# L3's and L2's softmax passes rebuilt around one-hots that are flipped on the way in, and expert-stage scatters issued in runs of three

## What was changed

- `L3Max`: the one-hot that marks the edges outside a node is taken from a row of node places, which is read from DRAM and broadcast to 128 partitions eight tiles at a time; VectorE makes eight flipped one-hots by one comparison. ScalarE makes two of the four diagonals, VectorE the two others in one instruction, and TensorE spreads them with a matrix of ones. Buffers go from 4 to 12 (diagonals), 8 banks are used, and a gather waits until the field 12 tiles back is done.
- `L3Sum`: the flipped one-hots come in the same way; TensorE turns each back by a bf16 matmul with the identity, and ScalarE copies it out of the bank. Before, VectorE built the one-hot of every tile and TensorE transposed it in fp32. Row buffers go from 8 to 16.
- `L2Project` and `L2Max`: the projections stay in fp32; the gathered row shrinks from 386 to 257 fp32 words; z is formed two tiles at a time by fp32 matmuls (identity times the rows, the fp32 one-hot times the window); diagonals, field and maximum are made four tiles at a time. The three-part bf16 table for L2's sum pass is written to DRAM by the project stage.
- Expert stage of layer 0: the five side scatters of a tile are split into two runs, with waits on the hidden layer and on the output of earlier tiles ahead of them.

```diff
...
+            if self.shared and k >= 4:
+                g.wait_ge(*self.e_hid[1].n(k - 3))
             g.indirect_dma_start(out=self.xg[k % self.RX], out_offset=None, in_=K.tabA, in_offset=row_index(self.tix, k)).then_inc(*self.rows_in.up(k))
-            if self.side and k >= 2:
+            if self.shared and k >= 2:
+                self.side.edges.gpsimd(g, 2)
+                if k >= 6:
+                    g.wait_ge(*self.e_y.n(k - 5))
+                self.side.edges.gpsimd(g, 1)
+                self.side.source.gpsimd(g, 2)
...
+    def vector(self, v, g):
+        v.wait_ge(*self.row_in.n(g))
+        v.tensor_scalar(self.ohT[g % self.BUFS], self.row[g % 2], self.K.lane[:, 0:1], None, ALU.is_equal).then_inc(*self.made.up)
...
+        for k in range(NTE):
+            v.wait_ge(*self.z.n(k // 2 + 1))
+            if k >= 2:
+                v.wait_ge(*self.score.n(k - 1))
+            v.scalar_tensor_tensor(out=self.jk[k % 2], in0=K.bank[k // 2 % self.NZ][:, k % 2 * D:(k % 2 + 1) * D], scalar=0.0, in1=pr.wat8,
+                                   op0=ALU.max, op1=ALU.mult, accum_out=pr.Ecol[:, k:k + 1]).then_inc(*self.score.up)
+            if k % 4 == 3 or k == NTE - 1:
+                g = k // 4
+                n = self.size(g)
+                four = slice(4 * g, 4 * g + n)
+                v.wait_ge(*self.line.n(g + 1))
+                v.wait_ge(*self.score.n(k + 1))
+                v.tensor_tensor(pr.Ecol[:, four], pr.Ecol[:, four], self.lin[:, four], ALU.add).then_inc(*self.whole.up)
+                if g >= self.LR:
+                    self.highest(v, g - self.LR)
+                if g >= self.RD:
+                    v.wait_ge(*self.field.n(g - self.RD + 1))
+                v.wait_ge(*self.whole.n(g + 1))
+                v.tensor_tensor(self.dg[g % self.RD][:, 0:n * 128].rearrange("p (t e) -> p t e", e=128), K.ident.unsqueeze(1).broadcast_to([128, n, 128]),
+                                pr.Ecol[:, four].unsqueeze(2).broadcast_to([128, n, 128]), ALU.mult).then_inc(*self.spread.up)
+                if g >= self.LR:
+                    self.lowered(v, g - self.LR)
...
+    def lay(self, p, g):
+        K, n = self.K, self.size(g) * 128
+        b = K.bank[self.NZ + g % self.NF]
+        if g >= self.NF:
+            p.wait_ge(*self.expo.n(4 * (g - self.NF) + 4))
+        p.matmul(b[0:PT, 0:n], self.pr.outside[:, 0:PT], self.flip.halves(4 * g, self.size(g)), start=True, stop=False)
+        p.wait_ge(*self.spread.n(g + 1))
+        p.matmul(b[0:PT, 0:n], K.ones[:, 0:PT], self.dg[g % self.RD][:, 0:n], start=False, stop=True).then_inc(*self.field.up)
 
     def tensor(self, p):
-        K, pr, LF, flip = self.K, self.pr, self.LF, self.flip
-        at = Offsets(K, ENG.PE, pr.wi2[0], 24 * 2 * DP)
+        K, pr, flip = self.K, self.pr, self.flip
+        at = Offsets(K, ENG.PE, pr.wi2[0], 24 * D)
         self.locs.tensor(p)
         p.wait_ge(*self.locs.turned.all)
-        for k in range(NTE + LF):
-            if k < NTE:
-                off = at.at(k)
-                p.wait_ge(*flip.ready(k))
-                p.wait_ge(*self.got.n(k))
-                if k >= 4:
-                    p.wait_ge(*self.score.n(k - 3))
-                split_sum(K, p, K.bank[k % 4], flip.at(k), pr.ps, off, self.gb[k % 8], pr.identB).then_inc(*self.z.up)
-            if k >= LF:
-                j = k - LF
-                b = K.bank[4 + j % 4]
-                p.wait_ge(*self.spread.n(j + 1))
-                if j >= 4:
-                    p.wait_ge(*self.expo.n(j - 3))
-                p.matmul(b[:, 0:128], self.oh[j % 5], self.dg[j % 5], start=True, stop=False)
-                p.wait_ge(*self.hole.n(j + 1))
-                p.matmul(b[:, 0:128], self.no[j % 5], pr.bigI, start=False, stop=True).then_inc(*self.field.up)
+        for q in range(NP):
+            k, n = 2 * q, min(2, NTE - 2 * q)
+            z = K.bank[q % self.NZ]
+            offs = [at.at(k + i) for i in range(n)]
+            p.wait_ge(*flip.ready(k))
+            for i in range(n):
+                p.wait_ge(*self.got.n(k + i))
+            if q >= self.NZ:
+                p.wait_ge(*self.score.n(2 * (q - self.NZ) + 2))
+            p.matmul(z[:, 0:n * D].rearrange("p (t d) -> p t d", d=D), K.ident, self.rows(k, n)[:, :, 0:D], start=True, stop=False)
+            for i in range(n):
+                m = p.matmul(z[:, i * D:(i + 1) * D], flip.at(k + i)[0:PT, :], pr.ps[0:PT, bass.ds(offs[i], D)], start=False, stop=(i == n - 1))
+            m.then_inc(*self.z.up)
+            if (q % 2 == 1 or q == NP - 1) and q // 2 >= self.LF:
+                self.lay(p, q // 2 - self.LF)
+        for g in range(NG - self.LF, NG):
+            self.lay(p, g)
...
+    RG, RD, BANKS, AHEAD, BUFS = 16, 12, 8, 12, 3
...
+            if k >= self.AHEAD:
+                g.wait_ge(*self.field.n(k - self.AHEAD + 1))
...
+    def flip(self, v, q):
+        if q >= self.BUFS:
+            v.wait_ge(*self.field.n(8 * (q - self.BUFS) + 8))
+        v.wait_ge(*self.row_in.n(q))
+        v.tensor_scalar(self.ohT[q % self.BUFS], self.row[q % 2], self.pr.lane, None, ALU.is_equal).then_inc(*self.made.up)
+
+    def diagonals(self, k, h, n):
+        return self.dg[k % self.RD][:, h * 128:(h + n) * 128]
...
     def vector(self, v):
-        K, pr = self.K, self.pr
+        K, pr, L = self.K, self.pr, self.BANKS
         at = Offsets(K, ENG.DVE, pr.wi4, 24 * 4)
-        for i in range(3, NTE + 7):
-            if i < NTE + 3:
-                k = i - 3
-                if k >= 4:
-                    v.wait_ge(*self.field.n(k - 3))
-                v.tensor_scalar(self.oh[k % 4][:, 0:PT], K.iota[:, 0:PT], K.locD[:, k:k + 1], None, ALU.is_equal)
-                v.tensor_scalar(self.no[k % 4][:, 0:PT], K.iota[:, 0:PT], K.locD[:, k:k + 1], 1.0, ALU.is_equal, ALU.subtract).then_inc(*self.oneh.up)
-            if 6 <= i < NTE + 6:
-                k = i - 6
+        self.flip(v, 0)
+        for i in range(NTE + L + 1):
+            if i < NTE:
+                if i % 8 == 0 and i // 8 + 1 < self.n_g:
+                    self.flip(v, i // 8 + 1)
+                v.wait_ge(*self.got.n(i))
+                if i >= self.RD:
+                    v.wait_ge(*self.field.n(i - self.RD + 1))
+                v.tensor_tensor(self.diagonals(i, 2, 2).rearrange("p (h e) -> p h e", h=2), K.ident.unsqueeze(1).broadcast_to([128, 2, 128]),
+                                self.gb[i % self.RG][:, D + 2:D + 4].unsqueeze(2).broadcast_to([128, 2, 128]), ALU.mult).then_inc(*self.half.up)
+            if L <= i < NTE + L:
+                k = i - L
                 v.wait_ge(*self.field.n(k + 1))
                 if k >= 4:
                     v.wait_ge(*self.kept.n(k - 3))
-                v.tensor_reduce(self.tm[k % 4][0:PT, 0:4], K.bank[k % 4][0:PT, :].rearrange("p (h e) -> p h e", h=4), AXX, ALU.max).then_inc(*self.top.up)
-            if i >= 7:
-                k = i - 7
+                v.tensor_reduce(self.tm[k % 4][0:PT, 0:4], K.bank[k % L][0:PT, :].rearrange("p (h e) -> p h e", h=4), AXX, ALU.max).then_inc(*self.top.up)
...
+            if k >= self.RD:
+                a.wait_ge(*self.field.n(k - self.RD + 1))
             gb = self.gb[k % self.RG]
-            for h in range(4):
-                a.activation(self.dg[k % 4][:, h * 128:(h + 1) * 128], K.ident, ACT.Copy, scale=gb[:, D + h:D + h + 1])
+            for h in range(2):
+                a.activation(self.diagonals(k, h, 1), K.ident, ACT.Copy, scale=gb[:, D + h:D + h + 1])
             a.activation(pr.A1[:, 4 * k:4 * k + 4], gb[:, D:AW], ACT.Copy).then_inc(*self.spread.up)
 
     def tensor(self, p):
         K, pr = self.K, self.pr
         for k in range(NTE):
-            b = K.bank[k % 4]
-            p.wait_ge(*self.oneh.n(k + 1))
+            b = K.bank[k % self.BANKS][0:PT, :]
+            inside = self.ohT[k // 8 % self.BUFS][:, k % 8 * 128:k % 8 * 128 + 128]
+            p.wait_ge(*self.made.n(k // 8 + 1))
+            if k >= self.BANKS:
+                p.wait_ge(*self.top.n(k - self.BANKS + 1))
+            p.matmul(b.rearrange("p (h e) -> p h e", h=4), pr.outside[:, 0:PT], inside.unsqueeze(1).broadcast_to([128, 4, 128]), start=True, stop=False)
             p.wait_ge(*self.spread.n(k + 1))
-            if k >= 4:
-                p.wait_ge(*self.top.n(k - 3))
-            p.matmul(b[0:PT, :], self.oh[k % 4][:, 0:PT], self.dg[k % 4], start=True, stop=False)
-            p.matmul(b[0:PT, :], self.no[k % 4][:, 0:PT], pr.bigI4, start=False, stop=True).then_inc(*self.field.up)
+            p.wait_ge(*self.half.n(k + 1))
+            p.matmul(b, K.ones[:, 0:PT], self.dg[k % self.RD], start=False, stop=True).then_inc(*self.field.up)
...
-    GB, RO, RG = 8, 18, 8
+    GB, RO, RG, BUFS = 8, 18, 16, 3
...
+    def flip(self, v, q):
+        if q >= self.BUFS:
+            v.wait_ge(*self.picked.n(8 * (q - self.BUFS) + 8))
+        v.wait_ge(*self.row_in.n(q))
```

(159 more changed lines are left out.)

150 lines of the change are left out of this document (78 added, 72 removed).

## What the kernel has to compute

```python
# L2: one score per edge, softmax over the edges of one source node
z = proj_s[src] + proj_t[dst]
z = where(z >= 0, z, 0.2 * z)
e = z @ W_attn.T
m = segment_max(e, src)
alpha = exp(e - m[src]) / segment_sum(exp(e - m[src]), src)[src]
out = segment_sum(feature[src] * alpha, dst) @ W_fc.T + b_fc
# L3: four scores (heads) per edge, softmax over the edges of one destination node
e = leaky_relu(a1[src] + a2[dst], 0.2)
m = segment_max(e, dst)
ex = exp(e - m[dst])
out = elu(segment_sum(ft[src] * (ex / segment_sum(ex, dst)[dst]), dst))
```

## Where the time went without the edit

| what | value |
|---|---|
| median of 3 runs | 5902.25 us (5894.59 to 5907.85) |
| profiled execution, its own time | 5894.33 us |
| span of the profiled execution | 5892.5 us |
| PE busy | 4529.2 us (77%) |
| DVE busy | 3848.1 us (65%) |
| POOL busy | 3549.4 us (60%) |
| ACT busy | 2184.7 us (37%) |
| granted TensorE clock, mean | 0.828 |

### One profiled run, no edit

The page is one execution under the profiler, slowest core; times in us unless marked ns, Lnnn a source line. Parts: engine busy times, 40 slices in busy tenths (PEclk is TensorE's granted clock), DMA queues, the critical chain, the costliest instruction groups (busy, mean ns, idle before and its releaser), DMA issues. The chain is left out here.

```text
span 5892.5 us, 91947 instructions
## 1 busy us (share of the span) xinstructions
PE 4529.2 (77%) x21663; PEld 2965.2 (50%) x21663; DVE 3848.1 (65%) x14461; ACT 2184.7 (37%) x7603; POOL 3549.4 (60%) x3819
## 2 busy tenths in 40 slices
PE   4668876869976777669578858998597599988868
PEld 3333334758853334334366646666495333346636
DVE  9987643131036775543589998997425599988875
ACT  0000001223333333212456555554143499954431
POOL 3767776677747775575577747775024277756620
PEclk9975567979976667755799989999597799999978
DMA  1053336678736775023177648896374377754400
GB/s 54 25 151 102 105 105 190 221 247 259 247 125 204 205 206 138 19 79 100 42 207 197 184 119 277 288 292 179 125 211 131 90 212 210 211 143 139 143 21 22
DMA packets 526131, 916.93 MB, mean 156 GB/s; under 512 B 100305, under 2 KB 382880, under 8 KB 517168
## 3 DMA queue, kind: packets, MB, share of 16 engines
q0 software_dynamic: 170800, 477.35, 28.9%
q1 hardware_dynamic: 294378, 305.07, 16.7%
q10 hardware_dynamic: 60438, 128.64, 7.1%
HBM read 739.33 MB, written 171.37 MB: 155 GB/s over the span
## 5 line engine op out<-in xcount | busy, mean ns | idle before, releaser
L1011 PE MATMUL bank<-small 128*125 128x256 f32 x1660 | 817.0, 610 | 276.9 <-DVE small L978 183.5
L959 POOL DMA_INDIRECT small<-tabA,idxD x830 | 803.4, 968 | 275.7 <-issue 194.3
L1011 PEld LDWEIGHTS bank<-small 128*125 128x125 f32 x1660 | 368.5, 275 | 724.5 <-DVE small L978 371.9
L1376 DVE COPY small<-bank 128x256 f32<-128x256 f32 x176 | 74.8, 425 | 717.7 <-PE bank L1431 717.7
L2632 ACT ACTIVATE small<-cst,small 128x128 f32<-128x128 f32 x1660 | 523.5, 385 | 11.4 <-DMA small<-tabC,idxD 11.2
L2590 POOL DMA_INDIRECT small<-tabC,idxD x415 | 394.3, 950 | 219.8 <-issue 92.1
L793 POOL DMA_INDIRECT recs<-pkS,rowS x391 | 384.9, 984 | 230.2 <-issue 103.3
L2356 POOL DMA_INDIRECT big<-tabB,idxD x415 | 394.7, 951 | 183.4 <-issue 93.4
L990 DVE TENSOR_TENSOR big<-big,bank 125x256 f32 x830 | 347.1, 418 | 229.6 <-PE bank L1011 214.7
L2170 POOL DMA_INDIRECT small<-tabT,idxS x415 | 396.2, 955 | 143.3 <-issue 91.4
L2643 PE MATMUL bank<-small 128*125 128x512 f32 x830 | 455.4, 631 | 13.9 <-ACT big L2633 8.8
(11 more groups left out here) (468 smaller groups left out, 11212.5 us busy)
## 6 DMA issues: line engine op xcount, KB each, us to landing
small<-eaS SPq DMA_DIRECT2D x830, 128.0 KB
big<-in_L_w ACTq DMA_DIRECT2D x56, 1024.0 KB
eaS<-small SPq DMA_DIRECT2D x415, 128.0 KB
big<-in_L2f_w ACTq DMA_DIRECT2D x64, 512.0 KB
ytab<-small ACTq DMA_DIRECT2D x176, 128.0 KB
big<-rowsS SPq DMA_DIRECT2D x52, 256.0 KB
small<-rowsD SPq DMA_DIRECT2D x52, 256.0 KB
small<-tabA,idxD POOLq DMA_INDIRECT x830
```

Source lines behind the costliest of these rows:

```text
L959: g.indirect_dma_start(out=self.gb[k % self.RG], out_offset=None, in_=K.tabA, in_offset=row_index(K.idxD, k)).then_inc(*self.got.up(k))
L1011: p.matmul(self.K.bank[k % 4][0:PT, 0:D], self.oh[k % self.RO][:, 0:PT], self.gb[k % self.RG], start=True, stop=True).then_inc(*self.summe ...
```

## Measured

New time over old: 1.0278, so slower.

The kernel got slower: 6066.76 us (median of 8 runs, 6058.45 to 6079.73) against 5901.31 us for the kernel before on the same chip, a ratio of 1.0278 with a 95% interval of 1.026 to 1.0295. The profiled execution has a span of 6059.3 us, 166.8 us more than before.

A forecast was written before the change was run, and what follows sets the result against it. VectorE was taken to pace `L3Sum`, and GpSimd's gathers `L3Max` and `L2Max`. 5902 us less 83 us in `L3Sum` plus 5 us in `L2Max` gave about 5825 us, range 5785 to 5880 us.

The forecast's parts named there:

- The sum pass saves 83 us, at 0.75 us a tile: `L3Sum`: without the per-tile one-hot, a tile falls from 0.952 to 0.75 us; 415 x 0.20 is about 83 us.
- The gather passes keep their length: `L3Max` and `L2Max`: GpSimd's 415 gathers, 1.26 us each, hold both passes, so neither gets shorter.
- The allowance: `L2Max`: 5 us allowed for TensorE's fp32 work, which grows to 2560 moving columns for four tiles.
- The way to the slower side: `L2Max`: fp32 matmuls and bf16 field take 1.46 us a tile, adding 83 us; kernel about 5925 us; slower given 0.09.
- The expert stage counted as zero: Expert stage of layer 0: it keeps its transfers and GpSimd's count is the same, so zero change.

## Review

### Why the prediction was wrong

The forecast was 5825 us, 77 us under the 5902.25 us known then; the kernel got 165 us slower. The main cause is a transfer in L3's sum pass that is asked for too late: the row from which VectorE makes the one-hots of eight tiles. VectorE stood 2.9 us for it in the mean of a group (106.7 us before 37 comparisons), and with the request alone put eight tiles earlier the pass fell from 501.0 to 359.4 us and the kernel from 6066.76 to 5928.86 us.

- **The sum pass saves 83 us, at 0.75 us a tile.** This is the step that failed. It priced the new comparison at its 484 ns, 0.06 us a tile, and that price was right (489 ns). It left out that the comparison brings an input which has to be fetched, while the old one-hot read a tile that was there already, and it did not ask when the fetch is issued. The request waits for the sum of a tile, and VectorE needs the row right after it has added that same tile. In one group, from the issue at 5517.90 us to the comparison at 5521.88 us, pass 3.98 us, and VectorE stands through all of them. Over the whole pass it stood 144.1 us before its comparisons; with the earlier request it stood 0.0 us there, and the pass was 141.6 us shorter.
- **What the stands did further.** TensorE's granted clock was 0.82 over the pass, against 0.97 before and 1.00 with the row asked for earlier. From 5503.5 to 5510 us it was 1.00; TensorE stood 1.21 us for an add within that stretch and 1.29 us after it, and from 5513 to 5518 us it was 0.50. The summing matmuls show it: the two instructions of one take 0.68 us at 2.4 GHz and 1.21 us at 1.2 GHz. The sum needs no term of its own for this: VectorE's stands alone make up the 141.6 us.
- **Even without the late row the term was too large.** The pass with the earlier request takes 0.866 us a tile and so saves 28.7 us, not 83 us. VectorE's busy time was sized rightly (265.28 us in the pass, 0.64 us a tile, against 0.66 forecast), but its seven small operations stand in one block of about 1.6 us, and TensorE, with four banks for its sums, waits for the adds behind them. A sum of busy times has no place for that. This is read from one group of the trace; no run tested it.
- **The gather passes keep their length.** Nearly right in the rule (GpSimd's gathers hold them, and 415 stay), wrong in taking a gather's time as given. In L3's maximum pass they rose from 950 to 986 ns, and with VectorE's broadcast multiply taken out they were at 948 ns and the pass at 518.6 us instead of 533.8 us. L2's maximum pass lost 16.8 us where 5 us were allowed; with its old code it lost 2.1 us. The allowance was for TensorE, for which the gathers waited only 11.9 us in 430 us; the gathers themselves took 1007 instead of 953 ns, all the long ones beside two wide VectorE instructions from 3160 us on, which no run took out one by one. The Trainium skill's page "SBUF — State Buffer", section "Who interferes with whom", says that a VectorE instruction with two inputs from SBUF contends with GpSimd only where GpSimd reads SBUF, and infers that such a multiply leaves the writing of descriptors alone. Here the multiply, with both inputs from SBUF, did hold up the gathers: with it away they were 38 ns shorter in the mean. Each gather also reads its row numbers from a tile on chip, so the runs do not tell whether the reading, as the page has it, or the writing was held up.
- **L2's sum pass was not in the forecast at all.** It lost 15.5 us with its code unchanged, because a table of offsets moved to another place on chip: with the table put back alone it took 519.7 us instead of 536.5 us.
- **The way to the slower side** that the forecast named, fp32 matmuls of L2's maximum pass at 1.46 us a tile, did not come about: 329 tiles took 431.5 us there, 1.31 us each, and that was gathers.
- **The stretches between the passes were not in it either**: +4.1, +1.8 and +8.6 us. The last is not the sum pass's own, for it stayed at 33.8 us, against 24.8 us before, with the old sum pass put back. Most of it is the end of L3's maximum pass: VectorE now reduces a field eight tiles behind its diagonals, and from the start of the last gather to VectorE's last instruction of that pass go 17.9 us, 10.8 us before.
- **The expert stage counted as zero** was borne out as far as can be seen: up to L2's maximum pass the two profiles differ by 0.1 us. But kernels with the same code up to there scatter by 17 us, and the new projections lie in the same stretch, so a few us either way would not show.

### What to carry to other kernels

When an operand that was made on chip is replaced by one that is fetched, look up what event lets the fetch go and what event needs it, in program order; if they are the same, most of the landing is paid in every round (here 2.9 us in the mean), however cheap the new instruction is. Where an engine that only issues transfers sets the pace of a pass, ask of each instruction that moves to VectorE whether it slows that engine. And compare all passes after a change, also those whose code did not change: here one of them lost 15 us to a tile that had only moved.

### What the runs showed of the hardware

- A load of 16 register values by TensorE's queue made it stand about 2.2 us with the table at one place of its partition (25 stands over 1 us, 59.0 us) and hardly at another (6 stands, 7.1 us), with the same instructions; the pass took 536.2 to 539.8 us in four profiled executions with the one place and 519.6 to 521.0 us in three with the other.
- A VectorE multiply of 128 x 256 fp32 with both operands on chip stretched gathers that GpSimd issued from 948 ns to up to 1295 ns, 986 ns in the mean. In L2's maximum pass the 128 x 512 multiply and a 128 x 1024 comparison with bf16 input and fp32 output ran beside every stretched gather between 3160 and 3420 us, up to 1.43 us long, and the gathers beside neither took 0.95 us at most; which of the two costs what was not tested.
